# Eight cores, two local-attention layers: another split of PSUM's banks and another order of the projection work

**Trace summary.** How to read it: one execution, slowest core, us unless ns; L and a number is a source line. 1 busy time by engine, 2 the same in 40 slices (tenths; PEclk the granted TensorE clock), 3 DMA queues, 4 the chain that set the end, 5 groups by cost and what they waited for, 6 DMA issues and landing times. The chain is left out here.

```text
span 3021.5 us, 47703 instructions; the slowest of 8 cores (2898.1 to 3021.5 us)
## 1 busy us (share of the span) xinstructions
PE 2572.4 (85%) x15442; PEld 1328.0 (44%) x15442; DVE 1382.4 (46%) x2681; ACT 1245.1 (41%) x1903; POOL 416.8 (14%) x518
## 2 busy tenths in 40 slices
PE   6899898898733688868999999978886799999996
PEld 2443333335411455534555555445553355555542
DVE  1432322222047566547634443355664673444367
ACT  1546665786722466654211111136664421111133
POOL 3000000000014000025200110110000531111022
PEclk9999999999966999988999999999997899999998
DMA  9212122202055100013012221010000505622002
GB/s 139 60 61 71 36 62 54 59 12 64 10 139 179 55 12 8 8 28 58 2 31 32 43 36 30 14 25 8 11 10 1 84 1 98 106 43 36 1 35 106
DMA packets 105635, 140.88 MB, mean 47 GB/s; under 512 B 8190, under 2 KB 83376, under 8 KB 105268
## 3 DMA queue, kind: packets, MB, share of 16 engines
q0 software_dynamic: 53744, 69.25, 14.2%
q1 hardware_dynamic: 45412, 58.04, 6.3%
q10 hardware_dynamic: 6240, 10.49, 1.1%
HBM read 164.85 MB, written 34.40 MB: 66 GB/s over the span
## 5 line engine op out<-in xcount | busy, mean ns | idle before, releaser
L1974 ACT ACTIVATE EF_gl<-psAll,pvc 128x427 bf16<-128x427 f32 (+1 forms) x264 | 163.2, 618 | 931.0 <-PE psAll L1919 930.8
L820 ACT ACTIVATE EA_ex<-psAll 128x1024 bf16<-128x1024 f32 (+4 forms) x600 | 447.7, 767 | 197.5 <-PE psAll L743 89.7
L2059 DVE SCALAR_TENSOR_TENSOR EF_h<-psAll,pvc,EF_gl 128x427 bf16<-128x427 f32 (+1 forms) x264 | 175.0, 663 | 597.2 <-ACT EF_gl L1974 576.1
L1538 ACT ACTIVATE EL_ex<-psAll,bias_l 128x1024 bf16<-128x1024 f32 (+3 forms) x240 | 208.2, 893 | 138.5 <-PE psAll L1472 138.3
L2045 DVE TENSOR_TENSOR EX<-EX,psAll 128x427 f32<-128x427 f32 x480 | 262.6, 591 | 3.9 <-PE psAll L1897 3.7
L1916 PE MATMUL psAll<-EXB,EWA 128*128 128x427 bf16 x1056 | 215.7, 348 | 35.4 <-POOL EXB L1815 35.4
L1428 PE MATMUL psAll<-EXB,EWA 128*128 128x256 bf16 (+1 forms) x1280 | 178.2, 282 | 66.0 <-DVE EL_V L1617 23.9
L1897 PE MATMUL psAll<-EF_h,EF_WB 128*128 128x427 bf16 (+1 forms) x1056 | 228.9, 346 | 0.5 <-DVE EF_h L2059 0.5
L1919 PE MATMUL psAll<-EXB,EWA 128*128 128x427 bf16 x1056 | 216.5, 348 | 0.0
L1897 PE MATMUL psAll<-EF_h,EWA 128*128 128x427 bf16 x1056 | 214.7, 345 | 0.0
L1916 PE MATMUL psAll<-EXB,EF_WB 128*128 128x427 bf16 (+1 forms) x1056 | 213.2, 345 | 0.0
(11 more groups left out here) (161 smaller groups left out, 3624.4 us busy)
## 6 DMA issues: line engine op xcount, KB each, us to landing
EWA<-w POOLq DMA_DIRECT2D x54, 256.0 KB, 8.2
EL_r<-rspill SPq DMA_DIRECT2D x24, 427.0 KB, 5.3
x0spill<-EX ACTq DMA_DIRECT2D x6, 1708.0 KB, 19.4
EX<-x0spill POOLq DMA_DIRECT2D x6, 1708.0 KB, 12.9
y<-EX SPq DMA_DIRECT2D x12, 854.0 KB, 4.2
EF_WB<-w POOLq DMA_DIRECT2D x36, 256.0 KB, 15.6
EA_xr<-xk SPq DMA_DIRECT2D x24, 256.0 KB, 3.4
EA_rd<-denspill SPq DMA_DIRECT2D x48, 128.0 KB, 2.9
```

Of the source, the lines that this page charges most:

```text
L820: a.activation(out=ex[n % NEX][:, :, lo:w], in_=B.ps[:, 2 * (n % 2):2 * (n % 2) + 2, lo:w], func=AF.Exp, scale=0.125).then_inc(exp_d, 1)
L1538: a.activation(out=ex[n % NEX][:, :, 0:w], in_=B.ps[:, 2 * (n % 2):2 * (n % 2) + 2, 0:w], func=AF.Exp, scale=8.0, bias=B.bias[:]).then_inc ...
L1974: a.activation(out=gl[n % 2][0:cw, 0:w], in_=B.bank(2 + n % 2)[0:cw, 0:w], func=AF.Gelu, bias=B.pcol(l, PV_B1G, c0 // 128)[0:cw, :]).then_ ...
L2059: v.scalar_tensor_tensor(out=h2[i % 2][0:cw, k, 0:w], in0=B.bank(n % 2)[0:cw, 0:w], scalar=B.pcol(l, PV_B1A, c0 // 128)[0:cw, :], in1=gl[n ...
```

**Old kernel.**

| what | value |
|---|---|
| median of three runs | 3024.04 us (3021.76 to 3055.83) |
| profiled execution | 3023.37 us, span 3021.5 us on core 4 |
| even cores | 3012.9 to 3021.5 us, clock 0.941 to 0.944 |
| odd cores | 2898.1 to 2907.7 us, clock 0.949 to 0.953 |
| core 4, 1100 to 1200 us (inside local layer 0) | PE busy 83.22, DVE 61.35, ACT 65.81 us, PEclk 1.00 |
| core 4, 1990 to 2345 us (local layer 1) | PE busy 277.23, DVE 197.75, ACT 208.18 us, PEclk 0.95 |

**Task.**

```python
x = layernorm(x + causal_attention(x))        # 4 sequences, 4096 x 1024, 16 heads
x0 = x
for l in range(2):                            # the two local layers
    h = shift_token(x)
    q, k, v = split(h @ wqkv[l])              # 8 heads of 64
    q = l2norm(q) * qs; k = l2norm(k) * ks
    q, k = rotary_xpos(q, k)
    # blocks of 512 rows see themselves and the 512 rows before, i-512 <= j <= i
    o = softmax(8 * q @ k.T + mask) @ v
    x = x + o @ wo[l]
    h = layernorm(shift_token(x)); a, g = split(h @ w1[l] + b1[l])
    x = x + (a * gelu(g)) @ w2[l] + b2[l]
x = layernorm(x + x0)
```

**Change tried.** Banks 4, 5 and 6 now serve the projection events in turn, and bank 7 alone holds the value sums of a tile of up to 256 rows, so each head pair waits for the `ab` of the pair just before it. For the wide last tile the events of that stretch go back to banks 4 and 5, and its value sums take 6 and 7. For a tile with 256 columns whose predecessor's output projection runs beside it, the order of the 18 events is the string `WAVE`; `PAUSE` adds gaps to the time line by which the events are spread over the slots, after R, N, T, V and O. ScalarE and VectorE get their orders from other offsets. No instruction's work changes in kind or size.

```diff
--- before.py
+++ after.py
@@ -1056,6 +1056,8 @@
 
 
 LLAG = 3
+WAVE = "RVVTNRTONROTORNTON"
+PAUSE = {"R": 1.05, "N": 0.19, "T": 6.33, "V": 0.95, "O": 1.76}
 HALO_BLOCKS = [(-4, 2), (-2, 2)]
 
 
@@ -1122,6 +1124,7 @@
         self.begin = [self.units.index((t, 0, self.groups[t][0])) for t in range(self.NLQ)]
         self.begin.append(len(self.units))
         self.aux, self.num, self.count = [], {}, {}
+        self.aux_in = []
         self.slots = [([], [], []) for _ in range(len(self.units) + LLAG)]
         self.before, self.behind = [], []
         self.end = {}
@@ -1156,6 +1159,8 @@
 
         b0, nb = self.blocks(p)
         n = 4 // self.per_bank(p)
+        if p > 0 and n == 2 and len(outs) == 4:
+            return self.wave(p, outs, rest)
         pieces = [(kq, j) for j in range(n) for kq in (("k",) if p < 0 else ("k", "q"))]
         fill = [("V", p, b0 + i) for i in range(nb)] + outs
         out = []
@@ -1171,6 +1176,17 @@
             out.append(("N", p) + u)
             rest = ("T", p) + u
         return out + fill, rest
+
+    def wave(self, p, outs, rest):
+
+        b0, nb = self.blocks(p)
+        pieces = [("k", 0), ("k", 1), ("q", 0), ("q", 1)]
+        due = {kind: [(kind, p) + u for u in pieces] for kind in "RN"}
+        due["T"] = [rest] + [("T", p) + u for u in pieces]
+        due["V"] = [("V", p, b0 + i) for i in range(nb)]
+        due["O"] = list(outs)
+        out = [due[kind].pop(0) for kind in WAVE]
+        return out, due["T"][0]
 
     def place(self):
         rest = None
@@ -1191,11 +1207,12 @@
                 evs, rest = [rest] + outs, None
             for ev in evs:
                 self.note(ev)
+            self.aux_in.append(evs)
             n0, n1 = self.begin[t], self.begin[t + 1]
             first = 0.0
             if t + 1 == self.NLQ:
                 first = 0.45
-            total = sum(self.matmuls(ev) * self.cost(ev) for ev in evs)
+            total = sum(self.matmuls(ev) * self.cost(ev) + PAUSE[ev[0]] for ev in evs)
             at = 0.0
             for ev in evs:
                 for j in range(self.matmuls(ev)):
@@ -1204,6 +1221,7 @@
                         share = max(share, first)
                     self.slots[n0 + int(share * (n1 - n0))][1].append((ev, j))
                     at += self.cost(ev)
+                at += PAUSE[ev[0]]
         for n, (t, hp, g) in enumerate(self.units):
             self.slots[n][0].append((t, hp, g))
             self.slots[n + LLAG][2].append((t, hp, g))
@@ -1211,6 +1229,22 @@
         for j in range(8 // self.per_bank(last)):
             self.note(("O", last, j))
             self.behind.append(("O", last, j))
+        wide = self.tile(last)[1] > 256
+        few = len(self.before)
+        for t in range(last):
+            few = max([few] + [self.aux.index(ev) + 1 for ev in self.aux_in[t]])
+        self.bank, self.earlier = [], []
+        at, holder = 0, {}
+        for m in range(len(self.aux)):
+            choice = (4, 5) if wide and m >= few else (4, 5, 6)
+            b = choice[at % len(choice)]
+            at += 1
+            self.bank.append(b)
+            self.earlier.append(holder.get(b))
+            holder[b] = m
+            if wide and m == few - 1:
+                self.last_on_six = holder[6]
+                at = 0 if holder[4] < holder[5] else 1
         for scores, parts, values in self.slots:
             for u in scores:
                 width = sum(hi - lo for s, lo, hi, at in group_blocks(self.R, self.l, u[0], u[2]))
@@ -1234,19 +1268,20 @@
             self.last_unit[(t, hp)] = n
 
     def scalar_order(self):
-        out = [(self.end[("S",) + u] + 0.3, ("S",) + u) for u in self.units]
-        out += [(self.end[ev] + 0.3, ev) for ev in self.aux if ev[0] == "N"]
-        out += [(self.end[("A",) + self.units[n]] + 0.3, ("D",) + th)
+        out = [(self.end[("S",) + u] + 0.8, ("S",) + u) for u in self.units]
+        out += [(self.end[ev] + 1.57, ev) for ev in self.aux if ev[0] == "N"]
+        out += [(self.end[("A",) + self.units[n]] + 0.36, ("D",) + th)
                 for th, n in self.last_unit.items()]
         return [ev for at, ev in sorted(out, key=lambda e: e[0])]
 
     def vector_order(self):
-        out = [(self.end[ev] + 0.3, ev) for ev in self.aux if ev[0] in "RVO"]
-        out += [(max(self.end[ev] + 0.3, self.end[("N",) + ev[1:]] + 1.9), ev)
+        out = [(self.end[ev] - 0.78, ev) for ev in self.aux if ev[0] == "R"]
+        out += [(self.end[ev] - 1.0, ev) for ev in self.aux if ev[0] in "VO"]
+        out += [(max(self.end[ev] + 0.3, self.end[("N",) + ev[1:]] + 1.23), ev)
                 for ev in self.aux if ev[0] == "T"]
-        out += [(self.end[("S",) + u] + 1.5, ("K",) + u) for u in self.units
+        out += [(self.end[("S",) + u] + 0.73, ("K",) + u) for u in self.units
                 if group_masks(self.R, self.l, u[0], u[2])]
-        out += [(self.end[("A",) + self.units[n]] + 2.2, ("M",) + th)
+        out += [(self.end[("A",) + self.units[n]] + 0.08, ("M",) + th)
                 for th, n in self.last_unit.items()]
         return [ev for at, ev in sorted(out, key=lambda e: e[0])]
 
@@ -1345,7 +1380,7 @@
             return slice(o, o + w)
 
         def abank(ev):
-            return B.bank(4 + AUX[ev] % 2)
+            return B.bank(P.bank[AUX[ev]])
 
         def both(ap, ev):
 
@@ -1369,13 +1404,13 @@
             w = LB[t][2]
             if w > 256:
                 return B.bank(6 + side)[:, 0:w]
-            return B.bank(6 + (4 * t + hp) % 2)[:, 256 * side:256 * side + w]
+            return B.bank(7)[:, 256 * side:256 * side + w]
 
         def release(eng, m):
 
-            if m < 2:
+            if m is None:
                 return
-            old = P.aux[m - 2]
+            old = P.aux[m]
             if old[0] == "R":
                 eng.wait_ge(rawd, RNUM[old] + 1)
             elif old[0] == "N":
@@ -1419,7 +1454,7 @@
                     p = ev[1]
                     r0, w = P.tile(p)
                     if j == 0:
-                        release(pe, m)
+                        release(pe, P.earlier[m])
                     if ev[0] == "R":
                         if m == 0:
                             pe.wait_ge(B.wa_ld, 128 * (l + 1))
@@ -1486,9 +1521,10 @@
                         pe.wait_ge(one_d, 1)
                     if g == gs[0]:
                         pe.wait_ge(vd, LAST_V[t])
-                        wait = k if LB[t][2] > 256 else k - 1
-                        if wait > 0:
-                            pe.wait_ge(abd, 2 * wait)
+                        if k > 0:
+                            pe.wait_ge(abd, 2 * k)
+                        if LB[t][2] > 256 and hp == 0:
+                            release(pe, P.last_on_six)
                     bl = group_blocks(R, l, t, g)
                     wide = LB[t][2] > 256
                     for side in range(2):
```

**After the run.** New time over old: 0.9538, so faster.

Against the kernel before, the changed kernel takes 0.9538 of the time (95% interval 0.9456 to 0.9619): the profiled execution took 2888.75 us in place of 3023.37 us. Two of the four timed runs were disturbed by a lower granted clock on one die and are left out, so the median of all four, 2967.24 us, doesn't show the effect. The even cores fell to 2881.3 to 2886.6 us, the odd ones, with fewer tiles of their own, to 2831.2 to 2838.3 us.

What follows compares the result with a forecast made beforehand. TensorE in its fixed order was taken to bound the local layers, on the early role. Half of about 90 us of projection-bank waits was taken as gained: 3024 - 45 = 2979 us, range 2947 to 3015.

Steps and rivals of the forecast that it cites:

- What bounds the stage: Local layers: TensorE, busiest at 83.22 of 100 us, runs in fixed order; the early role ends last, by over 110 us.
- half of some 90 us: Both local layers: half of the about 90 us of waits for projection banks counted as gained, 3024 - 45 = 2979 us.
- the three longest groups of waits: Local layer 0: V, O and R wait 17.3, 16.0 and 11.9 us for a projection bank, 45.2 us together.
- The wait for the value bank: Between head pairs: about 2.1 us stall if left as is; new offsets and 2 to 3.5 us of work leave little.
- The way to the slower side: Both local layers: some 72 narrow head pairs each stall 1.5 us on bank 7, 108 us against 90 gained, 3042 us.
- The tiles at the ends: Tiles at both ends of the local layers: without the new order they should gain less; no size given.
- ScalarE and VectorE come closer to their limit: Local layers: both helping engines come closer to their limit with the change; no size given.

**Why the prediction was wrong.**

- **The main cause.** The forecast was 2979 us, from 2947 to 3015; the measured time was 2888.75 us, against 3023.37 before. The gain is that TensorE no longer waits for a projection bank in the local layers, and that the new orders keep the price of that, a single bank for the value sums, from being paid. In local layer 0 of core 4 the waits for a projection bank went from 53.2 us to 1.5 us. Those on `ab`, the values that VectorE makes of a head pair's sums before the value bank is free, rose only from 14.4 to 19.9 us. The stage became 65.4 us shorter, layer 1 some 67 us, the kernel 134.6 us. Neither half does it: the bank split alone was slower, 3142.4 us against 3022.0, the orders alone gave 2991.0 us, with the waits for a projection bank as long as before (53.6 us).

- **What bounds the stage: right.** It was said that TensorE in its fixed order sets the pace, and that the cores of the early role end last. They still do, but by some 50 us in place of over 110, since the late cores gained less.

- **The step that failed is the last: half of some 90 us was taken as gained, which gave 2979 us.** Three sizes in it were off. First, the share: a discount of one half rested on no row, and all of the waits for a bank but 1.5 us a layer went. Between 1100 and 1200 us, in tiles with the new order, TensorE was busy for 99.77 of 100 us. Second, the sum: only the three longest groups of waits were added, 45.2 us a layer, and seven smaller groups of the same kind, 15 waits, added 8.0 us. Third, a wait seems to cost more than its idle time. A single matmul of 256 columns shows 0.27 us, while matmuls in a row start 0.11 us apart, so by this estimate every wait also has 0.16 us of draining that counts as busy. Some 65 waits fewer in all make about 10 us a layer, and TensorE's busy time fell by 13.1 us (of which up to 2 us is ten missing records). The Trainium skill, "Perfetto Trace Analysis", section "Identifying the Most-Contended Engine", says that matmul busy time is a bad measure of the distance to the limit, because matmuls are pipelined. This trace agrees: the same matmuls at the same mean clock (0.94) showed 283.4 us of busy time before and 270.2 us after.

- **The wait for the value bank: the mechanism was right, and so was its remedy.** It was said that the old orders would leave about 2.1 us of wait per pair; with the banks alone the wait was 2.09 us at most pairs. It was said that the denominators ahead of a norm, and a projection event R with its neighbours in the slot between two pairs, would cover a chain of 2.4 us from the first logarithm to `ab`. With the whole change the sums of a pair end at 1146.39 and its `ab` at 1148.99, and the next sums start at 1149.13 without a wait. Each part is needed: with the old offsets for ScalarE and VectorE it was 2959.2 us, with the old order on TensorE 2990.9 us, with the new event string spread evenly 2984.0 us, and with the new gaps but the old string 3082.3 us.

- **The way to the slower side was real, but not for the whole change.** It was priced at 3042 us, by 1.5 us a pair on 72 pairs. With the banks alone it cost 100 us more than that. Most pairs waited 2.09 us, and TensorE's clock, which the forecast left out, fell behind the waits: over the layer it was 0.82 in place of 0.93, and the same matmuls were busy for 322.3 us in place of 283.0.

- **The tiles at the ends: the forecast that they gain less hardly came true.** They don't have the new order, and all that waits on `ab` after the change, 12 waits with 17.2 us in the layer, lies outside the 100 us of the middle in which TensorE was busy throughout. But their waits for a projection bank went too. The seven tiles with the new order became 6.4 to 6.8 us shorter each, and the rest of the layer, three tiles and the first projections, 18 to 20 us. That ScalarE and VectorE come closer to their limit was right, but neither was reached in the middle: they were busy for 80.20 and 78.10 of 100 us (65.81 and 61.35 before).

**What to carry to other kernels.**

When a row shows waits of a bottleneck engine for a buffer, and the new buffer count gives each user a full further turn, take the whole sum of all such rows, add an estimate for the pipeline's draining per wait, then discount only by a new wait that you can price. Where a buffer is taken from another user, work out the chain until it is free again, and count the work that the in-order engine has between the two uses. Here 1.4 us of projection work against a chain of 2.6 us went with the loss of most of the gain, and 2.4 us and more kept it. Look at the order of each helping engine in that chain too: three operations on VectorE ahead of `ab` made it about 1 us longer. Buffers, placement and the orders of the helping engines had to be changed together in this kernel; the banks alone, and the gaps alone, were slower than no change.

**What the hardware showed that was not expected.**

- TensorE's clock fell behind short waits that came back at each pair. With the bank split alone and all orders as before, waits of 2.09 us came every 10 us, the granted clock of local layer 0 was 0.82, and stretches of some 3 us behind a wait ran at 1.2 GHz. In the kernel before, waits of up to 1.3 us every 8 us left it at 1.00 between 1100 and 1200 us. So did waits of 0.88 to 1.33 us at each pair, in the same stretch, with the old order on TensorE alone. The Trainium skill, "TensorE: Matmul & The Clock Gate", section "A second HAM failure mode: psum-queue depth-cycling", tells of a kernel in which frequent short idles of TensorE between groups of matmuls made the clock swing between its two levels; by that rule, the trace of the banks alone agrees (1.00 in the 3 us with most of the wait, 0.55 in the 3 us behind it).
- So a wait can cost more than its length. With the new gaps but the old sequence of events, waits on `ab` were 53 us a layer longer than with the whole change, some 106 us in both layers, while the time was some 190 us longer. Most of the rest is the lower clock: the same matmuls of a layer were busy for 306.7 us in place of 266.4, at a granted clock of 0.85 in place of 0.95.
